# Who issues the rows of maxima, and where the maxima and the values stand among the scores

## The chip, the cores and the metric

The kernel runs on the 8 cores of one Trainium2 chip. The cores do not talk to each other: each computes 256 of the 2048 output rows, and four cores share one of the two batch entries. The metric is the device time of the slowest core in microseconds (us). Five engines of a core work side by side, each through its own list of instructions: TensorE (PE; its weight loads are PEld), VectorE (DVE), ScalarE (ACT), GpSimd (POOL) and SyncE (SP), which here only issues DMA transfers. They meet through semaphores: an instruction counts one up, another engine waits for a count.

## What is computed

Two transformer layers over `x` of 2 x 1024 x 256 (float32), each with modulated layer norms. The change lies in the softmax attention of the first layer: 16 heads of 16 columns, each with 16 rotary columns beside them.

```python
k = jnp.concatenate([k_c, k_rb], axis=-1)
q = jnp.concatenate([q_c, q_rb], axis=-1)
scores = jnp.einsum('bhsd,bhtd->bhst', q, k) / math.sqrt(HEAD_DIM)
attn = jax.nn.softmax(scores, axis=-1)
ctx = jnp.einsum('bhst,bhtd->bhsd', attn, v_c)
```

After it come an output projection, 32 experts of which each token takes 8, a second layer with linear attention, and 8 experts with a shared one. These are untouched by the change.

## The kernel before

**The loop.** Each core computes keys and values for all 1024 tokens of its batch entry, and queries in two chunks of 512 (the attention of all 1024 tokens is needed by the second layer). The 16 heads are in 4 groups (G = 4) of 4 heads (HG = 4). One group with one chunk of queries is a half; there are 8 halves (HALVES), h = 0 to 7. A half has 8 steps, one for each tile of 128 keys, r = 0 to 7, so there are 64 steps, n = 8h + r. A step is, on TensorE, four scores (one per head, line 865, 128 x 512 each; here s0 to s3) and the values of the step before, `values(n - 1)` (line 879, 8 matmul records: 4 heads side by side in bank 3; here V). ScalarE takes the exponential of each score (line 631; here e0 to e3). The scores stand in three banks of PSUM in turn, so score k waits until the exponential of score k - 3 is done (`free_slot`, line 837).

**The maxima.** The softmax subtracts a maximum for each query, and the scores take it as a 97th row of the contraction: row 96 of the queries' stack `qst` holds the maxima, row 96 of the keys' stack holds -1. It is found ahead, by a cheaper matmul in float16: a maximum (`maximum`, line 785; matmul line 793, two matmuls at once, of 32 rows each; here M) fills a pair of banks, and VectorE reduces it (line 1255). Two pairs alternate, so maximum e waits for the reduction of e - 2. 16 maxima make one half's. The 112 maxima that do not come ahead of the loop, and the two last projections of queries and keys (line 757), fill slots among the scores (`slots_after`, line 301): 2 or 3 in each of steps 0 to 49, one in step 50, none from step 51 on. Steps 1, 2 and 3 hold three maxima each; step 6 the two projections and one maximum.

**The row of maxima.** In step r = 6 of half h TensorE transposes the maxima of half h + 1 (line 853; here T), behind the values and the slots of the step. ScalarE copies them out of PSUM into `mT` (line 578, in `max_row`) and issues the transfer of `mT` into row 96 of `qst` itself (line 582). The first score of the next half waits for that transfer (`mrow_ld`, line 864), and so does the next write to `mT` (line 575). Row 0 comes ahead of the loop; rows 1 to 7 are made in steps 6, 14, 22, 30, 38, 46 and 54.

**SyncE.** Its list in this phase: the loads of the stacks of the four groups (line 342; that of group 3 waits for rows 0 and 1, line 364), the four transfers of the sums of the first chunk (`load_sums(0)`, line 345, once ScalarE has copied the context of half 3, line 589, in step 32), three of its reciprocals (`load_reciprocals(0)`, line 352, once VectorE has them, steps 36 to 39), and the same for the second chunk behind the loop.

**Other work in the loop.** In steps r = 0 ScalarE copies the context of the half that has ended (line 589). TensorE spreads the reciprocals in steps 50 and 51 (line 885), runs the output projection of the first chunk in steps 52 and 53 (line 889, behind the second and the fourth score), transposes the normalised rows in step 56 (line 742), and computes router logits in step 58 (line 898).

Of the kernel before, what the change touches and what calls it, by code (L numbers as in the profile page):

```python
# [28 lines left out]
CH = 512  # L29
# [3 lines left out]
G, HG = 4, 4  # L33
# [15 lines left out]
HALVES = 2 * G  # L49
# [15 lines left out]
def build(nc, a, out):  # L65
    with ExitStack() as ctx:
# [28 lines left out]
        kst, qst = stacks[:, :, 0], stacks[:, :, 1]  # L95
# [12 lines left out]
        mT = part(O_HT + 6144, CH, F16)[0:HG]  # L108
# [103 lines left out]
        def ctx_cols(g, lo, n):  # L212
# [24 lines left out]
        max_ready, max_free, m_ready, mps_ready, mT_ready, mrow_ld = (  # L237
            sem("max_ready"), sem("max_free"), sem("m_ready"), sem("mps_ready"), sem("mT_ready"), sem("mrow_ld"))
# [62 lines left out]
        def slots_after(n, i):  # L301

            def taken(m):
                first = min(m, FIRST)
                return min(BEFORE + first * SLOTS_FIRST // FIRST + (m - first) * RATE // (5 * HG), len(slots))
            of_step = range(taken(n * HG), taken((n + 1) * HG))
            return {1: of_step[0:1], 3: of_step[1:2], HG: of_step[2:]}.get(i, ())

        def unit(u):

# [16 lines left out]
        @block.sync  # L327
        def _(sp):
            sp.dma_start(cT[:, :], a["cT"]).then_inc(ld_c, 16)

            sp.dma_start(wmod[:, 0, :, 0:2 * D], a["wmod0"][:, :, 0:2 * D]).then_inc(ld_mod[0], 16)
            sp.dma_start(x[:, CT:NT, :], a["x"][CH:S, :].rearrange("(n p) d -> p n d", p=P)).then_inc(ld_x[1], 16)
            sp.wait_ge(ld_up, 3 * 16)
            sp.dma_start(wmod[:, 0, :, 2 * D:6 * D], a["wmod0"][:, :, 2 * D:6 * D]).then_inc(ld_mod[1], 16)
            sp.dma_start(wmod[:, 1], a["wmod1"]).then_inc(ld_mod[2], 16)
            for dst, src in ((bd[:, :], a["bd"]), (bd8[:, :], a["bd8"])):
                sp.dma_start(dst, src).then_inc(ld_const, 16)

            def load_stack(g, k):

                for i in range(HG):
                    sp.dma_start(stacks[k * QK:(k + 1) * QK, g, :, i, :],
                                 key_and_query(g, i, k)).then_inc(stack_ld[g], 16)

            def load_sums(c):

                sp.wait_ge(pv_copied, G * (c + 1))
                for g in range(G):
                    sp.dma_start(sums[32 * g:32 * (g + 1), c, :],
                                 ctx_cols(g, c * CH, CH)[DH:P:32, :]).then_inc(ld_sums[c], 16)  # L350

            def load_reciprocals(c):
                sp.wait_ge(rsum_ready, c + 1)
                for k in range(3):
                    sp.dma_start(rT[k * H:(k + 1) * H, c, :], sparts[:, c, k, :]).then_inc(ld_rT[c], 16)

            for g in range(G):
                sp.wait_ge(hi_done, 4 * (g + 1))
                if g == 2:

                    sp.wait_ge(gps_ready, 2)
                    sp.wait_ge(row_copied, 3)
                if g == 3:
                    sp.wait_ge(mrow_ld, 2 * 16)
                load_stack(g, 0)
                sp.wait_ge(lo_done, 4 * (g + 1))
                load_stack(g, 1)
                load_stack(g, 2)
                if g == 0:

                    sp.wait_ge(row_copied, 3)
                    sp.dma_start(mod[:, :, :].rearrange("p l m -> p (l m)")[:, 4:16],
                                 mod_row).then_inc(ld_modcols, 16)

            load_sums(0)
            load_reciprocals(0)
            load_sums(1)
            load_reciprocals(1)
            sp.wait_ge(wT_ready, NC)
            sp.dma_start(routing_d, wT).then_inc(st_routing, 16)  # L380
            sp.wait_ge(st_routing, 16)
            sp.wait_ge(moe[0]["wb_ready"], NF0)
            for j in range(NF0):
                if j == BKV_AT:
                    sp.wait_ge(w_split, PAIRS0 + PAIRS1)
                    sp.dma_start(bkv, a["bkv1"]).then_inc(ld_bkv, 16)
                if j >= AHEAD:
                    sp.wait_ge(moe[0]["wgu_done"], NF0 + j - AHEAD + 1)
                e0, e1 = j * P // I0, (j * P + P - 1) // I0
                cut = e1 * I0 - j * P  # L390
                for p0, p1, e in ((0, cut, e0), (cut, P, e1)):
                    sp.dma_start(wbc[p0:p1, j % AHEAD, :],
                                 routing_d[e:e + 1, :].to_broadcast([p1 - p0, CH])).then_inc(ld_wbc[j % AHEAD], 16)
            sp.wait_ge(moe[0]["down_done"], NC * NF0)
            for dst, s_ in ((wo1[:, :, :], a["wo1"]), (bo1, a["bo1"])):
                sp.dma_start(dst, s_).then_inc(ld_l1, 16)
            sp.wait_ge(x_new, 2 * NT + 2 * NO)
            sp.dma_start(out.rearrange("(n p) d -> p n d", p=P), x[:, 0:NO, :]).then_inc(out_done, 16)
            sp.wait_ge(out_done, 16)
# [103 lines left out]
        def _(act):  # L503
# [67 lines left out]
            def max_row(h):  # L571

                act.wait_ge(mps_ready, h + 1)
                if h:
                    act.wait_ge(mrow_ld, h * 16)
                else:
                    act.wait_ge(latps_ready, 2 * NC)
                nc.scalar.activation(mT, bank[row_slot(h) % 3][0:HG, 0:CH // 2].bitcast(F16),  # L578
                                     ACT.Copy).then_inc(mT_ready, 1)
                q, g = divmod(h, G)  # L580
                act.wait_ge(mT_ready, h + 1)
                act.dma_start(qst[96:97, g, :, q * CH:(q + 1) * CH], mT).then_inc(mrow_ld, 16)

            def copy_context(h):

# [39 lines left out]
            for n in range(STEPS):  # L625
                h, r = divmod(n, NT)
# [99 lines left out]
        def _(pe):  # L726
# [70 lines left out]
            def fill_slot(e):  # L797

                if e >= 2:
                    kind, *at = slots[e - 2]  # L800
                    if kind == "project":
                        pe.wait_ge(lo_done, 2 * (2 * at[0] + at[1] + 1))
                    elif kind == "values":
                        pe.wait_ge(v_done, CT * (at[0] + 1))
                    else:
                        pe.wait_ge(max_free, at[0] + 1)
                kind, *at = slots[e]
                if kind == "project":
                    project(pair(e), *at)
                elif kind == "values":  # L810
                    project_values(pair(e), *at)
                else:
                    maximum(pair(e), *at)
# [91 lines left out]
            for e in range(BEFORE):  # L905
# [3 lines left out]
                if slots[e][0] == "maximum" and slots[e][1] in BESIDE:  # L909

                    n, k = divmod(BESIDE.index(slots[e][1]), KT)
# [29 lines left out]
            for n in range(STEPS):  # L941
                h, r = divmod(n, NT)
                if n == 0:
                    pe.wait_ge(ld_minus[0], 16)
                if n == 2 * NT:
                    pe.wait_ge(ld_minus[1], 16)
                for i in range(HG):
                    score(h, r, i)
                    if n == 0:
                        keep_clock(up16[0][:, 0, :], 3, 2)  # L950
                    for e in slots_after(n, i):
                        fill_slot(e)
                    if i % 2 and n in (OUT0, OUT0 + 1):
                        if n == OUT0 and i == 1:
                            pe.wait_ge(norm_done, G)
                            pe.wait_ge(wos_ready, G)
                        t = 2 * (n - OUT0) + i // 2
                        out_proj(t, 4 + t)
                    if i % 2 and n == LOGITS0:
                        if i == 1:  # L960
                            pe.wait_ge(ld_gw, 48)
                        logits(1, 0, gw0, E0, 6, i // 2, 2)
                if n:
                    values(n - 1)
                for e in slots_after(n, HG):
                    fill_slot(e)
                if r == ROW_AT and h < HALVES - 1:
                    max_transposes(h + 1)

                if n in (SPREAD0, SPREAD0 + 1):  # L970
                    if n == SPREAD0:
                        pe.wait_ge(max_free, MAXIMA)
                        pe.wait_ge(ld_selB, 16)
                        pe.wait_ge(ld_rT[0], 48)
                    for g in range(2 * (n - SPREAD0), 2 * (n - SPREAD0) + 2):
                        spread(0, g, 4 + g)
                if n == TR0:
                    norm_tr(1, 0)
# [734 lines left out]
```

## Time and profile before

| | |
|---|---|
| median of 3 runs | 545.01 us (543.16 to 545.12) |
| the profiled execution's own time | 544.51 us |
| its span, slowest core (core 4) | 542.5 us; the 8 cores 538.4 to 542.5 |
| granted TensorE clock, mean of the cores | 0.987 to 0.992 of full speed |
| busy: PE, DVE, ACT, POOL | 94%, 67%, 48%, 31% of the span |
| the loop of 64 steps | 56.8 us (first score) to 258.3 us |

The 2.0 us between the span and the execution's own time lie around the first and the last instruction. The busy times are shares over the whole span; what bounds the loop is read in the order of time, from which matmul starts when. A matmul's record of 0.39 us overlaps the next: two scores that follow each other without a wait start 0.21 us apart, so starts and not ends are compared. In the timeline, a record that merges several instructions gives the time from the first start to the last end, and "idle before" names what ended the engine's idle time.

### The profile page before, as it was taken

Reading aid. Unit: us, or ns where it says so; the run is one execution under the profiler, and the core shown is the slowest. Engines: PE = TensorE matmul, PEld = TensorE weight load, DVE = VectorE, ACT = ScalarE, POOL = GpSimd, SP = SyncE. Lnnn points to the kernel's source line nnn. Section 1 sums busy time; section 2 is a strip of 40 time slices with the busy share of each in tenths; the row PEclk is TensorE's granted clock in tenths of the full one; section 3 lists DMA queues with packets and bytes.
Section 4 is the critical chain, followed back from the end, with each engine's and each line's share of the span. In section 5 each row is a group of like instructions: output and inputs, shape, how many; then the busy total and the mean of one; then the engine's idle time right before and its main releaser. Section 6 shows DMA issues by size and latency. Waiting matters only on the chain.

```text
span 542.5 us, 7901 instructions; the slowest of 8 cores (538.4 to 542.5 us)
## 1 busy us (share of the span) xinstructions
PE 508.6 (94%) x2945; PEld 238.0 (44%) x2945; DVE 364.2 (67%) x614; ACT 262.5 (48%) x484; POOL 170.6 (31%) x295
## 2 busy tenths in 40 slices
PE   8889999999999999988999999999999999987896
PEld 4323222222222222531455666656565565645574
DVE  4678898888889997355555368676664555584554
ACT  3523677776777767387422142532442163322531
POOL 4502950000000355849992039993000000020000
PEclk9989999999999999999999999999999999988899
DMA  5753645300000030313331003224322122000000
GB/s 158 210 145 90 145 99 156 78 0 2 0 2 3 5 118 1 117 60 116 120 118 62 1 0 117 70 106 103 79 62 62 52 60 68 10 30 0 2 1 19
DMA packets 15733, 35.89 MB, mean 66 GB/s; under 512 B 3966, under 2 KB 5726, under 8 KB 15468
## 3 DMA queue, kind: packets, MB, share of 16 engines
q1 hardware_dynamic: 11376, 17.49, 12.8%
q0 software_dynamic: 3584, 17.29, 9.8%
q10 hardware_dynamic: 736, 0.62, 0.5%
q8 instruction: 23, 0.38, 0.3%
q14 instruction: 14, 0.11, 0.1%
HBM read 28.62 MB, written 0.33 MB: 53 GB/s over the span
## 4 chain that ended last, share of the span: by engine, by line
PE 73%; DVE 14%; ACT 6%; DMA 3%; issue 2%; ACTq 1%; SPq 0%; DVEq 0%
PE psum L1033 24%; PE psum L1106 11%; PE psum L879 10%; PE psum L865 10%; DVE mpart L1255 6%; PE psum L793 5%; PE psum L889 3%; ACT shared L631 2%; DMA x<-in_x 2%; PE psum L985 1%; PE psum L748 1%; PE psum L1056 1%; DVE arena L1247 1%; ACT arena L578 1%; DVE st L1190 1%
## 5 line engine op out<-in xcount | busy, mean ns | idle before, releaser
L1255 DVE TENSOR_REDUCE mpart<-psum 128x2 f16<-128x1024 f32 x128 | 150.2, 1218 | 19.9 <-PE psum L793 18.9
L631 ACT ACTIVATE shared<-psum 128x512 f32<-128x512 f32 x256 | 132.8, 604 | 48.9 <-PE psum L865 48.8
L1033 PE MATMUL psum<-arena 128*128 128x512 f16 (+1 forms) x720 | 154.4, 361 | 1.2 <-DVE shared L1506 0.7
L677 ACT ACTIVATE shared<-psum 128x512 f32<-128x512 f32 (+1 forms) x60 | 33.2, 554 | 141.5 <-PE psum L1033 141.3
L1506 DVE TENSOR_TENSOR shared<-psum,shared 128x512 f32<-128x512 f32 (+1 forms) x56 | 36.6, 653 | 95.0 <-PE psum L1033 91.5
L1033 PEld LDWEIGHTS psum<-arena 128*128 128x128 f16 x720 | 70.6, 99 | 61.7 <-issue 1.7
L865 PE MATMUL psum<-arena 97*128 97x512 f16 x256 | 82.3, 386 | 9.7 <-ACT shared L631 8.9
L470 POOL CAST arena<-stage 128x256 f16<-128x256 f32 x114 | 41.9, 414 | 149.9 <-PE psum L879 118.2
L1106 PE MATMUL psum<-arena,shared 128*128 128x256 f16 x648 | 80.6, 273 | 1.1 <-DVE shared L1418 0.9
L474 POOL TENSOR_TENSOR arena<-stage,arena 128x256 f16<-128x256 f32 x114 | 78.0, 714 | 1.6
L1106 PEld LDWEIGHTS psum<-arena,shared 128*128 128x128 f16 x648 | 62.3, 98 | 20.2 <-DVE shared L1418 2.1
L879 PE MATMUL psum<-shared,arena 128*32 128x512 f32 x512 | 68.2, 604 | 0.1
L865 PEld LDWEIGHTS psum<-arena 97*128 97x128 f16 x256 | 19.8, 97 | 77.6 <-ACT shared L631 56.7
L793 PE MATMUL psum<-arena 32*128 32x512 f16 x256 | 49.7, 389 | 2.5 <-DVE mpart L1255 1.2
L1418 DVE TENSOR_TENSOR shared<-arena,shared 128x512 f16<-128x512 f32 (+1 forms) x60 | 42.4, 707 | 1.9 <-ACT shared L670 1.9
L670 ACT ACTIVATE shared<-arena 128x512 f16<-128x512 f32 (+1 forms) x60 | 34.8, 579 | 5.5 <-DVE arena L1524 5.5
L793 PEld LDWEIGHTS psum<-arena 32*128 32x128 f16 x256 | 11.9, 91 | 57.8 <-DVE mpart L1255 31.0
L495 POOL TENSOR_TENSOR arena<-arena,gate 128x256 f32<-128x256 f32 x2 | 1.9, 945 | 105.4 <-DMA arena<-in_bo 105.4
L818 PE MATMUL psum<-arena 128*128 128x512 f16 (+1 forms) x79 | 21.5, 417 | 1.4 <-DVE arena L1184 1.4
L1524 DVE TENSOR_TENSOR arena<-psum,shared 128x512 f32<-128x512 f32 (+1 forms) x32 | 19.7, 615 | 0.5 <-PE psum L1056 0.5
L1524 DVE TENSOR_TENSOR arena<-onehot,shared 128x512 f32<-128x512 f32 x24 | 16.4, 684 | 1.3 <-DMA onehot<-routing_d 1.3
L879 PEld LDWEIGHTS psum<-shared,arena 128*32 128x32 f32 x512 | 10.1, 108 | 15.5 <-ACT shared L631 11.8
(172 smaller groups left out, 405.9 us busy)
## 6 DMA issues: line engine op xcount, KB each, us to landing
stage<-in_w_moe POOLq DMA_DIRECT2D x19, 768.0 KB, 5.2
arena<-arena SPq DMA_DIRECT2D x48, 128.0 KB, 2.7
onehot<-routing_d SPq DMA_DIRECT2D x16, 192.0 KB, 3.1
onehot<-routing_d SPq DMA_DIRECT2D x16, 128.0 KB, 3.0
arena<-in_wmod SPq DMA_DIRECT2D x1, 1536.0 KB, 13.2
arena<-in_wmod SPq DMA_DIRECT2D x1, 1024.0 KB, 7.5
onehot<-routing_d SPq DMA_DIRECT2D x16, 64.0 KB, 2.9
onehot<-in_onehot POOLq DMA_DIRECT2D x1, 768.0 KB, 7.9
```

What stands on the lines that cost most here:

```text
L470: ins = v.tensor_copy(w_h[:, k, o], src[:, k, o])
L474: ins = v.tensor_tensor(w_l[:, k, o], src[:, k, o], w_h[:, k, o], ALU.subtract)
L631: nc.scalar.activation(probs[:, r % 2, i, :], bank[score_slot(h, r, i) % 3], ACT.Exp, scale=DH ** -0.5).then_inc(exp_done, 1)
L793: ins = mm(ps[:, o * CH:(o + 1) * CH], srcq[rows, g, 0, q * CH + t * P:q * CH + (t + 1) * P], srck[rows, g, 0, kh * CH:(kh + 1) * CH], sta ...
L865: mm(bank[slot % 3], kst[0:97, g, i, r * P:(r + 1) * P], qst[0:97, g, i, q * CH:(q + 1) * CH], start=True, stop=True).then_inc(s_ready, 1)
L879: ins = mm(bank[3][32 * i:32 * i + 32, :], vals[:, r, c:c + 32], probs[:, r % 2, i, :], start=(r == 0), stop=(r == NT - 1))
L1033: ins = mm(bank[b][:, 0:w], W[:, j, wh, o:o + P], h[:, k, cols], start=(n == 0), stop=(n == len(terms) - 1))
L1106: ins = mm(bank[t // 2][:, (t % 2) * D:(t % 2 + 1) * D], act_h[:, tau % 4, t * P:(t + 1) * P], W[:, jw, wh, 2 * D:3 * D], start=(j == 0 an ...
L1255: v.tensor_reduce(mpart[:, h % 2, kh, t * HG + 2 * j:t * HG + 2 * j + 2], ps.rearrange("p (o s) -> p o s", o=2), AX.X, ALU.max).then_inc(m ...
L1418: v.tensor_tensor(alo[:, tau % 4, 0:w], wgu[:, tau % 2, 0:w], ahi[:, tau % 4, 0:w], ALU.subtract).then_inc(s["a_ready"], 1)
L1506: v.tensor_tensor(gu[:, e, 0:w], bank[4][:, 0:w], sil[:, e, 0:w], ALU.mult).then_inc(s["u_read"], 1)
L1524: v.tensor_tensor(wgu[:, e, 0:w], weight, gu[:, e, 0:w], ALU.mult).then_inc(s["wgu_done"], 1)
```

## The change

Three things change. (1) SyncE, not ScalarE, issues the transfers of rows 2 to 7 of the maxima; rows 0 and 1 stay with ScalarE. In SyncE's list rows 2, 3 and 4 stand behind the last load of the stacks, row 5 between the sums and the reciprocals of the first chunk, rows 6 and 7 behind these reciprocals. ScalarE no longer waits for its own copy of these rows. (2) In a step with slots, the first slot moves from behind the second score to behind the first: score, slot, score, score, score, slot, values, rest, where it was score, score, slot, score, score, slot, values, rest. (3) In a step without slots (51 to 63) the values of the step before stand behind the third score and not behind the fourth. No instruction is added or removed but ScalarE's six waits and SyncE's six.

```diff
-            return {1: of_step[0:1], 3: of_step[1:2], HG: of_step[2:]}.get(i, ())
+            return {0: of_step[0:1], 3: of_step[1:2], HG: of_step[2:]}.get(i, ())
+
+        def in_step(n):
+
+            return any(slots_after(n, i) for i in range(HG + 1))
...
+            def load_max_row(h):
+
+                q, g = divmod(h, G)
+                sp.wait_ge(mT_ready, h + 1)
+                sp.dma_start(qst[96:97, g, :, q * CH:(q + 1) * CH], mT).then_inc(mrow_ld, 16)
+
+            for h in range(2, G + 1):
+                load_max_row(h)
             load_sums(0)
+            load_max_row(5)
             load_reciprocals(0)
+            for h in range(6, HALVES):
+                load_max_row(h)
             load_sums(1)
...
                 q, g = divmod(h, G)
-                act.wait_ge(mT_ready, h + 1)
-                act.dma_start(qst[96:97, g, :, q * CH:(q + 1) * CH], mT).then_inc(mrow_ld, 16)
+                if h < 2:
+                    act.wait_ge(mT_ready, h + 1)
+                    act.dma_start(qst[96:97, g, :, q * CH:(q + 1) * CH], mT).then_inc(mrow_ld, 16)
...
                     for e in slots_after(n, i):
                         fill_slot(e)
+                    if i == 2 and n and not in_step(n):
+                        values(n - 1)
...
-                if n:
+                if n and in_step(n):
                     values(n - 1)
```

## Rows read from the trace of the kernel before

**Rows 1.** The page's chain that ended last, shares of the span by engine.
```profile
PE 73%; DVE 14%; ACT 6%; DMA 3%; issue 2%; ACTq 1%; SPq 0%; DVEq 0%
```

**Rows 2.** Busy time by stretch, core 4: stretch, length, engines with counts, PEclk, DMA, GB/s.
```profile
75.90:157.50 81.60, 77.98 (x459) 19.56 (x456) 69.58 (x65) 59.58 (x115) 3.93 (x6) 1.00 0.19 48
```

**Rows 3.** Timeline of PE, step 34: start, length, engine, line, operation, count, idle before.
```profile
163.18 0.60 PE L865 MATMUL psum<-arena 97*128 97x512 f16 x2
163.71 0.39 PE L793 MATMUL psum<-arena 32*128 32x512 f16 x2
164.03 0.67 PE L865 MATMUL psum<-arena 97*128 97x512 f16 x2
164.64 0.39 PE L793 MATMUL psum<-arena 32*128 32x512 f16 x2
164.96 1.07 PE L879 MATMUL psum<-shared,arena 128*32 128x512 f32 x8
165.95 0.60 PE L865 MATMUL psum<-arena 97*128 97x512 f16 x2
```

**Rows 4.** Timeline of ACT, a copy of the context and an ordinary step.
```profile
160.40 0.60 ACT L589 ACTIVATE arena<-psum 128x512 f32<-128x512 f32 x1 [0.36 <-PE psum L879]
...
166.44 2.06 ACT L631 ACTIVATE shared<-psum 128x512 f32<-128x512 f32 x4 [0.71 <-PE psum L865]
```

**Rows 5.** Timeline of all engines in step 31, where row 4 of the maxima leaves.
```profile
153.45 0.61 PE L865 MATMUL psum<-arena 97*128 97x512 f16 x2
153.56 0.59 ACT L578 ACTIVATE arena<-psum 4x512 f16<-4x512 f16 x1 [0.53 <-PE psum L853]
...
154.17 0.60 ACTq L582 DMA_DIRECT2D arena<-arena  x1
...
154.31 0.39 PE L865 MATMUL psum<-arena 97*128 97x512 f16 x1
...
154.88 2.06 ACT L631 ACTIVATE shared<-psum 128x512 f32<-128x512 f32 x4 [0.73 <-PE psum L865]
...
155.53 0.39 PE L865 MATMUL psum<-arena 97*128 97x512 f16 x1 [0.83 <-ACT shared L631]
```

**Rows 6.** Timeline, row 1's issue and the load of group 3's stack that waits for it.
```profile
82.13 0.61 ACTq L582 DMA_DIRECT2D arena<-arena  x1
...
83.91 4.21 SPq L342 DMA_DIRECT2D arena<-arena  x4
```

**Rows 7.** Timeline of SP, what it issues in the loop behind the stacks.
```profile
161.02 2.43 SPq L349 DMA_DIRECT2D sums<-arena  x4
180.53 1.89 SPq L355 DMA_DIRECT2D wt_place<-sparts  x3
```

**Rows 8.** The page's DMA issues, the stack loads: KB each, median us to landing.
```profile
arena<-arena SPq DMA_DIRECT2D x48, 128.0 KB, 2.7
```

**Rows 9.** Timeline of PE, a step without maxima (step 60) and the next.
```profile
247.37 0.82 PE L865 MATMUL psum<-arena 97*128 97x512 f16 x3
248.50 0.39 PE L865 MATMUL psum<-arena 97*128 97x512 f16 x1 [0.32 <-ACT shared L631]
248.82 1.06 PE L879 MATMUL psum<-shared,arena 128*32 128x512 f32 x8
249.82 0.82 PE L865 MATMUL psum<-arena 97*128 97x512 f16 x3
```

**Rows 10.** Timeline of PE in step 52, and in step 55, where row 7 leaves.
```profile
218.68 1.99 PE L889 MATMUL psum<-wsel,arena 128*128 128x256 f32 x8 [0.63 <-DVE arena L1310]
...
233.91 0.39 PE L865 MATMUL psum<-arena 97*128 97x512 f16 x1 [0.93 <-ACT shared L631]
```

**Rows 11.** Timeline of DVE at the loop's start and in step 6, differences behind projections.
```profile
56.34 2.48 DVE L1247 TENSOR_TENSOR arena<-psum,arena 128x512 f16<-128x512 f32 x4 [3.41 <-ACT arena L561]
...
80.27 1.29 DVE L1247 TENSOR_TENSOR arena<-psum,arena 128x512 f16<-128x512 f32 x2 [0.67 <-ACT arena L561]
```

**Rows 12.** Timeline of PE, a maximum that waits for VectorE (three such, 65.01 to 71.80).
```profile
65.01 0.39 PE L793 MATMUL psum<-arena 32*128 32x512 f16 x2 [0.20 <-DVE mpart L1255]
```

## The prediction

> **What bounds the kernel now.** I read first the chain that ended last, by engine [rows 1]: TensorE holds 73% of it, and ACT's own queue, in which its transfers are issued, appears with 1%. Then busy time by stretch [rows 2]: in the loop TensorE is busy 78.0 of 81.6 us at a granted clock of 1.00, so no part of this stretch is at the lower clock. VectorE is busy 69.6 and ScalarE 59.6: neither is the bound over the whole stretch, but either may end single waits. Which ones is read from the starts in the timeline.
>
> An ordinary step with two maxima [rows 3]: s0 starts at 163.18, the next step's s0 at 165.95, a period of 2.77 us. Its parts, start to start: s0 to s1 0.21 (two scores in a record of 0.60, one being 0.39), s1 to M 0.32, M to s2 0.32, s2 to s3 0.28 (record 0.67 less 0.39), s3 to M 0.33, M to V 0.32, V to the next s0 0.99. Only s2 to s3 is longer than its kind, 0.28 for 0.21: s3 waits for e0. e0 starts 0.49 after s0 (166.44 behind 165.95) [rows 3, 4], and s3 starts 1.13 after s0, so 0.65 lies between the start of an exponential and the score that it lets go. The step is therefore a closed ring: s0, 0.49, e0, 0.65, s3, 0.33, M, 0.32, V, 0.99, s0: 2.78. ScalarE's idle 0.71 per step [rows 4] is a result of that ring, not a reserve that could be filled. Whatever delays e0 delays the step; whatever moves about between s0 and s3 costs nothing as long as it fits into 1.14.
>
> In steps 7, 15, ..., 55 something does delay e0 [rows 5]. Behind s0 (153.45) ScalarE copies the row of maxima (153.56 to 154.15), issues the transfer (154.17, 0.60) and starts e0 at 154.88, 1.43 after s0 instead of 0.49. s3 follows at 155.53, again 0.65 behind e0, with TensorE idle for 0.83. This is the wait that the first part of the change goes at.
>
> **Part 1, the rows on SP.** Removed from ScalarE: six issues. Without one, e0 follows the copy as an exponential follows the copy of the context: 160.89 behind 160.40, 0.49 (its row starts at 160.40; four exponentials in 2.06 with 0.60 for the last give the same spacing, 0.49) [rows 4]. So e0 starts at 0.11 + 0.49 = 0.60 after s0, s3 at 0.60 + 0.65 = 1.25 and not 2.08: **0.83 less per row** at most. s2 waits for the copy too, but starts at 0.86 anyway. VectorE doesn't take the time back: it is busy 69.6 of 81.6 us [rows 2], which is 2.36 of a step of 2.77, and the step with a row is then still 1.25 + 0.33 + 0.32 + 0.99 = 2.89 long. I take 0.82, since M, s1, s2 need 1.06 of the 1.25 and leave room. Five rows (2 to 6) lie in steps with maxima: -4.1. Row 7 lies in step 55, where s3 idles 0.93 [rows 10] against 0.32 in a step without a row [rows 9]: -0.6. Row 1 stays as it is.
>
> Two weighed sentences, by themselves. The Trainium skill (DMA: Bandwidth & Descriptors, "Issuing engines are not separate DMA queues") says that starting transfers from another engine saves only the issuing sequencer's time, which is usually small against the transfer; by that alone the six rows would give 6 x 0.60 = 3.6 us. The rows here show a saving of 0.83 for an issue of 0.60, since the engine's restart (0.11 behind the issue) goes with it, and show it on the path and not beside it; the trace decides for 0.82.
>
> **Does the row still land in time?** It is needed by s0 of the step behind, 2.89 after this s0 in the changed kernel. SP can issue it when the copy ends, 0.70, plus waking: in the rows for ACT 0.02 (154.15 to 154.17), for SP behind the context's copy 0.02 as well (161.00 to 161.02) [rows 4, 5, 7]. That leaves 2.17 for issue and flight. Row 1, issued at 82.13, let SP go on at 83.91, 1.78 later [rows 6]: room 0.39. Bounds: 1.78 from that row, and 2.7, the median of SP's stack loads of 128 KB [rows 8], which would cost 0.53 in each of five steps, 2.7 in sum. I take 1.78: same bytes, same places, an idle queue. Row 7 is needed later still. What is queued on SP: rows 2 to 4 stand behind the last stack loads, whose first projections are done in step 6 (four issued from 83.91 in 4.21, eight more to follow) [rows 6], eight steps ahead of row 2; row 5 (step 38) stands behind four sums issued from 161.02 in 2.43, in step 32, and rows 6 and 7 (steps 46, 54) behind the reciprocals of 180.53 in step 39 [rows 7]. The reciprocals in turn stand behind row 5, which is copied at the end of step 38, ahead of them. Nobody is blocked.
>
> **Part 2, the first slot behind s0.** Some 44 ordinary steps. The new order s0, M, s1, s2 costs 0.32 + 0.32 + 0.21, then 0.21 to s3: 1.06, and s3 waits for e0 until 1.14. A lone M between scores costs the same wherever it is, since the number of changes between the two kinds stays. e1 is late by some 0.15, which nobody awaits, as s1 of the next step comes long after. So: 0 per step. VectorE gets the first maximum 0.21 earlier, and its idle time grows elsewhere. Exceptions, each a cost: in step 0 the first slot must wait for VectorE's differences of the projections before (four from 56.34 in 2.48, the second done at 57.7) where it would stand at 57.4: 0.3. In step 6 the first slot is a projection of 1.3 us that keeps s1 and so e1 to e3, the copies of the second projection behind them and its differences (80.27) [rows 11] later: up to 0.3, taken 0.2. Gain on the other side: nowhere taken; three maxima wait 0.20 for VectorE in steps 1 to 3 [rows 12], where the period of 3.39 is three reductions, whatever their places. Sum: +0.5, bounds -1.2 (all such waits gone, 0.2 x 3 and some 0.6 of smaller ones) and +5.3 (rival below).
>
> **Part 3, values behind s2 in steps 51 to 63.** The step now [rows 9]: 247.37 to 249.82, 2.45: s0, 0.49, e0, 0.65, s3, 0.32, V, 0.99, s0. Changed: s2, 0.32, V, 0.99, s3, 0.49, e3, 0.65, s2: 2.45 again. Three banks in turn don't know which score is the first of a step; the ring is merely cut at another place. At the edges: in step 51 the values start without waiting for s3's bank, so the spreads come 0.4 earlier, and the projection that waits for them (idle 0.63) [rows 10] moves along; at the end the last score stands behind values(62), +0.5. Net 0, bounds -0.8 and +0.5.
>
> **Sum.** -4.1 - 0.6 + 0.5 + 0 = -4.2 us. The later stages hang on the loop's end and move with it. Against the profiled execution (544.51) this is 540.3; that execution lies 0.5 below the median of the runs shown (545.01), from which it would be 540.8. I forecast **540.5**.
>
> **The rivals.**
> - *Crowding before s3* (chance 0.12). If M between s0 and s1 costs more than a record shows, for instance because s1's weights can no longer be loaded under s0, the 1.06 passes 1.14. With 0.2 more it is 1.26: +0.12 x 44 = +5.3, which eats the gain: 545.6. Against: M to score is 0.32 in all places of rows 3. For: s0 and M have not stood side by side.
> - *Row lands late, slower* (0.05). A transfer from SP's queue that takes L from issue to use costs L - 2.17 at the first score of the next half, and the saving of 0.82 is gone at L = 2.99. With L = 3.5: +1.33 x 5 = +6.7 against -4.7, and +0.5: 547.0. Against: 1.78 in rows 6; for: SP's median of 2.7 in rows 8, though for 128 KB.
> - *The row's stall isn't the issue's* (0.05). If e0 is held by something else that is over at the same time, nothing of part 1 comes: 545.0. Against: the gap of 0.11 between the issue's end and e0.
> - *Even spacing pays* (0.12). The waits for VectorE vanish (-1.2) and the edges of part 3 give their -0.8 with step 0 and 6 free: 540.3 - 2.0 - 0.5 = 537.8.
> - *The forecast*, 0.66: 539 to 542.3.
>
> **How the numbers follow.** A measurement of this kernel tells about 0.5% (2.7 us) from no change: faster is below 542.3. Faster: 0.66 + 0.12 less 0.03 for the forecast's own edge, 0.75. Within: crowding, the stall that stays and that edge, 0.19. Slower 0.06. The range of 8 in 10 leaves out half of each end: 537.6 to 543.8.
>
> **What would show it.** In the timeline of the changed kernel: in steps 15, 23, 31, 39, 47 e0 0.60 behind s0 and s3 1.25 behind it, idle 0.1 to 0.2 and not 0.83 (part 1); no wait for a transfer before the first score of a half (landing); ordinary steps of 2.77 with records s0 alone, M, then three scores, s3 1.14 behind s0 (part 2); steps of 2.45 from 53 on (part 3); the loop of 201.5 us 4 to 5 us shorter. I am wrong if ordinary steps have another length than 2.77, since each 0.1 there is 4.4 us.

## The result, and the profile after

The change makes the kernel faster by half a per cent: 541.79 us in the median of 13 runs (539.06 and more) against 545.02 of 13, a ratio of 0.9949 with an interval of 0.9927 to 0.9970, or -2.8 us (the two medians differ by 3.2). Forecast were 540.5 and a range of 537.6 to 543.8. The executions with one die at a lower clock are left out of all ratios below, and since this leaves a few kernels with one or two executions, the experiments are judged by the length of the loop in their profiled one.

The cores of the kernel after (span, mean granted clock), where those of before spread from 538.4 to 542.5:

```profile
core 0: 534.5 us, clock 0.990
...
core 3: 538.8 us, clock 0.981
```

The page's chain that ended last, shares by engine; it answers to [rows 1]:

```profile
PE 78%; DVE 13%; ACT 4%; issue 2%; DMA 2%; ACTq 0%; DVEq 0%
```

TensorE has 5 points more of the chain and ScalarE with its issues 3 less. Busy time by stretch of core 4 of before, over its whole loop (stretch, length, busy PE, PEld, DVE, ACT, POOL with counts, granted clock, DMA share, GB/s):

```profile
56.80:258.30 201.50, 190.59 (x1100) 52.82 (x1100) 159.13 (x194) 144.81 (x279) 70.40 (x122) 1.00 0.21 59
```

and the same view of the kernel after:

```profile
57.40:253.50 196.10, 190.38 (x1101) 53.28 (x1102) 160.14 (x194) 148.46 (x280) 70.80 (x122) 1.00 0.23 60
```

TensorE does the same work, 190.6 and 190.4 us by its records; its idle time fell from 10.9 to 5.7. That is all the change does. From the first score to the end of the last values the loop takes 201.6 before and 195.8 after (195.7 to 196.1), on every core at full clock: **-5.7 to -5.8 us**, and the time fell by 2.8. Both the larger gain in the loop and the smaller one in the time need their explanation.

**A step with a row.** TensorE, core 4, step 31, in which row 4 of the maxima leaves; it answers to [rows 5]:

```profile
152.13 0.39 PE L881 MATMUL psum<-arena 97*128 97x512 f16 x1
152.45 0.39 PE L809 MATMUL psum<-arena 32*128 32x512 f16 x2
152.77 0.97 PE L881 MATMUL psum<-arena 97*128 97x512 f16 x3
153.68 0.39 PE L809 MATMUL psum<-arena 32*128 32x512 f16 x2
153.99 1.07 PE L895 MATMUL psum<-shared,arena 128*32 128x512 f32 x8
```

All engines of the same core in the same step:

```profile
152.73 2.05 ACT L647 ACTIVATE shared<-psum 128x512 f32<-128x512 f32 x4
...
152.85 0.57 SPq L383 DMA_DIRECT2D arena<-arena  x1
```

e0 starts 0.60 behind s0 (152.73 behind 152.13) where it was 1.43, as forecast. s3 is the last of three scores whose record ends at 153.74; one takes 0.39, so it starts at 153.35, 1.22 behind s0; 1.25 was forecast and 2.08 was before. From values to values the five steps with rows 2 to 6 measure, on core 0, 3.89, 3.90, 3.92, 3.90 and 4.35 before and 3.06, 3.07, 3.06, 3.06 and 3.50 after: -4.2 in sum. The 0.83 is more than the issue's 0.60: with it go the 0.02 ahead of it, the 0.11 behind it [rows 5] and 0.10 more, since e0 now follows the copy's start by 0.49, while the issue had to wait for the copy's end (0.59).

**An ordinary step**, TensorE of core 4, step 34 (the last line is the next step); it answers to [rows 3]:

```profile
163.78 0.39 PE L881 MATMUL psum<-arena 97*128 97x512 f16 x1
164.10 0.39 PE L809 MATMUL psum<-arena 32*128 32x512 f16 x2
164.42 0.89 PE L881 MATMUL psum<-arena 97*128 97x512 f16 x3
165.24 0.39 PE L809 MATMUL psum<-arena 32*128 32x512 f16 x2
165.56 1.06 PE L895 MATMUL psum<-shared,arena 128*32 128x512 f32 x8
166.56 0.39 PE L881 MATMUL psum<-arena 97*128 97x512 f16 x1
```

Again 2.78. M starts 0.32 behind s0 and s1 0.32 behind M; s3 (164.42 + 0.89 - 0.39 = 164.92) stands 1.14 behind s0, at the moment that the ring allows and not later. Steps 1 to 3 are 3.39 as before.

**Does the row land in time?** All engines of core 4, step 47, where row 6 leaves:

```profile
199.03 0.39 PE L881 MATMUL psum<-arena 97*128 97x512 f16 x1
199.14 0.59 ACT L593 ACTIVATE arena<-psum 4x512 f16<-4x512 f16 x1 [0.87 <-PE psum L869]
...
199.75 0.64 SPq L383 DMA_DIRECT2D arena<-arena  x1
...
200.89 1.06 PE L895 MATMUL psum<-shared,arena 128*32 128x512 f32 x8
...
202.01 0.38 PE L881 MATMUL psum<-arena 97*128 97x512 f16 x1
```

SP issues the row 0.02 behind the copy. The next half's first score starts 1.12 behind the values where 0.99 to 1.00 is usual, and 2.26 behind the issue; on core 0 it stands 2.35 behind the issue, and from values to values it is 2.97 for 2.78. Four of the eight cores wait so at row 6 (2.26 to 2.35). On the four others the score stands 2.14 to 2.15 behind the issue, as at rows 2, 3 and 5 on every core, and nothing is waited for (row 4, behind a third maximum: 2.46). Row 7 is later still on this core: its issue is at 228.29, its first score at 230.60, 2.31 behind, with 0.57 of idle time that ends with the transfer, and 2.70 from values to values. On the seven other cores row 7's score stands only 1.84 to 1.88 behind the issue, and values to values are 2.40, the length without a wait. So 1.84 to 1.88 us from issue to use is enough in most cases, but single rows 6 and 7 need 2.26 to 2.35. What delays these is open: in the 2.31 us of row 7 the DMA engines of core 4 are busy for a share of 0.60, but on core 6, where row 7 is in time, for 0.56 of the same stretch, and in row 6's for 0.02.

**A step without maxima**, TensorE of core 4, steps 61 and 62; it answers to [rows 9]:

```profile
245.30 0.39 PE L881 MATMUL psum<-arena 97*128 97x512 f16 x1 [0.26 <-ACT shared L647]
245.62 1.06 PE L895 MATMUL psum<-shared,arena 128*32 128x512 f32 x8
246.62 0.82 PE L881 MATMUL psum<-arena 97*128 97x512 f16 x3
247.70 0.39 PE L881 MATMUL psum<-arena 97*128 97x512 f16 x1 [0.26 <-ACT shared L647]
```

The values stand behind the third score, the wait is the third's, and a step is 2.40 long where it was 2.45. ScalarE's exponentials of the same core, from the one of the last score of step 61 on:

```profile
247.04 2.07 ACT L647 ACTIVATE shared<-psum 128x512 f32<-128x512 f32 x4 [0.33 <-PE psum L881]
```

That score, the first of the three from 246.62, starts behind the values, and its exponential starts 0.42 behind it, where e0 stood 0.49 behind s0. The score that it lets go starts at 247.70, 0.66 behind. That makes the step shorter; why the exponential starts sooner here is not shown.

### The profile page after: what moved, and what is told of

Its sections match the earlier page's. It is cut to its first block, busy times and chain, and to the rows that moved or that the text cites. A ratio compares the mean times of both kernels' runs of the same rounds, so it can differ in the third digit from the quotient of the medians.

```text
span 538.8 us, 7901 instructions; the slowest of 8 cores (534.5 to 538.8 us)
## 1 busy us (share of the span) xinstructions
PE 510.9 (95%) x2945; PEld 239.8 (45%) x2945; DVE 364.7 (68%) x614; ACT 266.1 (49%) x484; POOL 170.1 (32%) x295
## 4 chain that ended last, share of the span: by engine, by line
PE 78%; DVE 13%; ACT 4%; issue 2%; DMA 2%; ACTq 0%; DVEq 0%
PE psum L1051 25%; PE psum L1124 12%; PE psum L881 11%; PE psum L895 11%; PE psum L809 6%; DVE mpart L1273 5%; PE psum L905 3%; DVE arena L1265 1%; DMA x<-in_x 1%; PE psum L1003 1%; PE psum L764 1%; PE psum L1074 1%; ACT shared L647 1%; PE psum L758 1%; DVE st L1208 1%
## 5 line engine op out<-in xcount | busy, mean ns | idle before, releaser
L647 ACT ACTIVATE shared<-psum 128x512 f32<-128x512 f32 x256 | 137.4, 600 | 41.3 <-PE psum L881 40.6
L895 PEld LDWEIGHTS psum<-shared,arena 128*32 128x32 f32 x512 | 10.1, 108 | 16.7 <-ACT shared L647 12.1
```

The source lines that it names most:

```text
L647: nc.scalar.activation(probs[:, r % 2, i, :], bank[score_slot(h, r, i) % 3], ACT.Exp, scale=DH ** -0.5).then_inc(exp_done, 1)
L895: ins = mm(bank[3][32 * i:32 * i + 32, :], vals[:, r, c:c + 32], probs[:, r % 2, i, :], start=(r == 0), stop=(r == NT - 1))
```

## The experiments

Each kernel is an edit of the kernel after or before. "Loop" is the time from the first score to the end of the last values, on cores at full clock: 201.6 before, 195.8 after.

**e1, the rows alone.** The kernel after without parts 2 and 3:

```diff
-            return {0: of_step[0:1], 3: of_step[1:2], HG: of_step[2:]}.get(i, ())
+            return {1: of_step[0:1], 3: of_step[1:2], HG: of_step[2:]}.get(i, ())
...
-                    if i == 2 and n and not in_step(n):
-                        values(n - 1)
...
-                if n and in_step(n):
+                if n:
```

> Part 1 alone: SP issues rows 2 to 7, slots and values stay where they were. Loop from the first score to the end of the last values: 201.6 us before, 195.8 with the whole change. My theory (the rows carry nearly all of it): 5 x 0.86 + 0.7 less, loop 196.6. Rival (the order carries what the prediction missed, 1.6 us and more): loop 197.5 or longer. If the stall in steps 15, 23, 31, 39, 47 were not the issue's: 201.

Loop 196.3, **-5.3**. The five rows with maxima beside them give 0.83 to 0.86 each, 4.2, and step 24, behind one of them, 0.30 more: there e0 had started 0.78 behind s0 before and starts 0.48 behind it now. Row 7 gives 0.82 to 0.85, and not the 0.6 taken.

**e2, the slot alone**, an edit of the kernel before:

```diff
-            return {1: of_step[0:1], 3: of_step[1:2], HG: of_step[2:]}.get(i, ())
+            return {0: of_step[0:1], 3: of_step[1:2], HG: of_step[2:]}.get(i, ())
```

> Part 2 alone: the first slot behind the first score, rows issued by ScalarE, values behind the fourth score. My theory (the ring through e0 and s3 sets the step, not the place of the maximum): ordinary steps stay 2.77, loop 201.6 plus 0.1, less 0.5 for the maxima that no longer wait for VectorE: 201.2. Rival (crowding before s3): steps of 2.8 to 2.9, loop 203 to 206. Rival (even spacing pays): loop below 200.5.

Loop 201.6: **nothing**. Step 0 is 0.16 longer on core 0, 0.14 to 0.24 over the cores (0.3 was charged), step 6 as long as it was (0.2 was charged), and step 22 is 0.16 shorter, where a wait for VectorE is gone.

**e3, the values alone**: the kernel before with the third part of the diff.

```diff
+                    if i == 2 and n and not in_step(n):
+                        values(n - 1)
...
-                if n:
+                if n and in_step(n):
```

> Part 3 alone: values behind the third score in steps 51 to 63. As predicted (the ring is only cut elsewhere, net 0): loop 201.6 and steps of 2.45. After the changed kernel's trace (steps of 2.40, exponential 0.42 and not 0.48 behind its score): 10 x 0.05 less, loop 201.0. Rival (part 3 pays where the output projection stands, steps 51 to 55): 200.5 or less.

Loop 200.65, **-0.95**; ratio 1.0003 [0.9963, 1.0044], too coarse to see it. Where it comes from is read from places that all kernels share. Start times on TensorE, core 0, counted from the start of `values(49)`:

| | before | e1 | e3 | after |
|---|---|---|---|---|
| first block of the output projection | 5.76 | 5.75 | 5.37 | 5.37 |
| transposition for row 7 | 18.61 | 18.60 | 17.95 | 17.95 |
| transposes of step 56 | 24.77 | 23.94 | 23.51 | 23.12 |
| the last values, `values(63)` | 44.42 | 43.60 | 43.44 | 43.05 |

The 0.39 ahead of the first block is the 0.4 that the prediction saw. 0.27 more come until row 7's transposition, not traced further. Then e3 takes 5.56 from there to the transposes of step 56 for 6.16: with the values between s2 and s3 this stretch, in which ScalarE still issues row 7, loses 0.60 of the 0.83 that the issue costs. 0.28 is lost again by the end (19.93 from the transposes to the last values for 19.65), though five steps are 2.40: the one behind the router's logits takes 2.78 for 2.46, and the last values wait 0.69 for the last exponential. In the full change row 7's stall can be taken only once: this stretch gives 0.83 by e1, 0.60 by e3, and 0.99 (5.17 for 6.16) by both. **The overlap of 0.44 explains why the parts (-5.3, 0, -0.95) don't add up to -5.8.**

**e4, the rows late.** How near is the landing? SP issues a second transfer of the same row, to a scratch in DRAM, ahead of each row (its end is waited for behind the kernel's last transfer):

```diff
                 sp.wait_ge(mT_ready, h + 1)
+                sp.dma_start(late_d, mT).then_inc(ld_late[h % 2], 16)
                 sp.dma_start(qst[96:97, g, :, q * CH:(q + 1) * CH], mT).then_inc(mrow_ld, 16)
```

> The changed kernel, and ahead of each of the six rows SP issues one more transfer of the same 4 KB into a scratch tensor, which makes the row's own issue some 0.6 us later. Theory (rows land with almost no room: row 6 made TensorE wait 0.12, row 7 0.57): nearly all of the 0.6 is waited, in each of the six rows, less the step's third maximum where there is one: loop 195.8 + 3.0 = 198.8, waits for the transfer named in the trace before s0 of steps 16, 24, 32, 40, 48, 56. Rival (room of 0.39 as predicted): 0.25 each, loop 197.0.

The extra issue is short (0.24 to 0.32), so the rows leave only 0.3 to 0.37 later. Loop 196.5 to 196.7 on the four cores at full clock, **+0.6 to +0.8**. All engines of core 0, step 15 with row 2:

```profile
106.41 0.32 SPq L385 DMA_DIRECT2D late_d<-arena  x1
106.78 0.69 SPq L386 DMA_DIRECT2D arena<-arena  x1
...
108.72 0.38 PE L886 MATMUL psum<-arena 97*128 97x512 f16 x1
```

1.94 from issue to first score, which starts 0.16 later than usual behind the values. On these cores the score of row 2 stands 1.90 to 1.94 behind the issue, those of rows 3 and 5 1.84 to 1.87. The lateness costs 0.12 to 0.16 at row 2, at most 0.03 at rows 3 and 5, nothing at row 4, all of it at row 6 (3.16 to 3.27 from values to values, for 2.78 to 2.97 in the kernel after), and 0.1 to 0.2 at row 7 (0.4 on one core). Of the reserve of 0.39 that the prediction saw, 0.2 is there at row 2, 0.3 at rows 3 and 5, and none to rely on at row 6.

**e5, the kernel after again**, no edit.

> The changed kernel once more, beside the next three, for the stretches outside the loop. In its first profile the eight cores spent 283.6 us on average behind the loop (282.5 to 284.3), those of before 282.3 (280.2 to 284.1). If the change itself lengthens the work behind the loop (rival), the mean is 283.2 to 284 again; if the cores' clock outside the loop varies from execution to execution (theory), it lies between 282 and 283 on cores at full clock in the loop. Loop 195.8 in either case.

Ratio 0.9933 [0.9906, 0.9959]. Loop 195.8 on six cores, 197.3 and 198.8 on two. What lengthens one of them, TensorE of core 5 at the end of step 7, where row 1 leaves, still issued by ScalarE:

```profile
84.21 0.39 PE L881 MATMUL psum<-arena 97*128 97x512 f16 x1 [0.70 <-ACT shared L647]
84.53 0.41 PE L809 MATMUL psum<-arena 32*128 32x512 f16 x2
84.87 1.94 PE L895 MATMUL psum<-shared,arena 128*32 128x512 f32 x8
```

and the same core by stretches (granted clock third from the end):

```profile
84.00:86.00 2.00, 1.79 (x11) 0.39 (x11) 1.80 (x2) 1.62 (x4) 1.15 (x2) 0.69 0.09 22
86.00:88.00 2.00, 2.00 (x8) 0.34 (x5) 0.28 (x2) 0.56 (x1) 0.00 (x0) 0.50 0.88 178
...
90.00:92.00 2.00, 2.00 (x11) 0.16 (x3) 1.08 (x1) 0.29 (x2) 0.00 (x0) 0.60 0.98 271
```

Behind an idle time of 0.70 the values take 1.94 instead of 1.06: the clock has fallen from 1.00 to 0.50 (2.4 to 1.2 GHz), and it comes back around 91.6. In the profiled execution of before core 2 shows such a fall at the same place, behind 0.84 of idle time and for half as long. In e5 core 3 falls there too, at 84.4 and for half as long; the six other cores have this idle time and keep their clock.

**e6, two maxima together**: would fewer changes between the two kinds of matmul pay?

```diff
-            return {0: of_step[0:1], 3: of_step[1:2], HG: of_step[2:]}.get(i, ())
+            return {0: of_step[0:2], HG: of_step[2:]}.get(i, ())
```

> The changed kernel with both of the first two maxima of a step behind the first score: score, maximum, maximum, score, score, score, values. Theory (the ring s0, e0, s3, maximum, values): the maximum leaves the stretch behind s3, an ordinary step takes max(1.14, 0.32 + 0.21 + 0.32 + 0.21 + 0.21) + 0.32 + 0.99 = 2.58 instead of 2.77; VectorE then becomes the bound around steps with three maxima, which give some of it back: loop 188 to 192. Rival (VectorE's two pairs block, the second maximum waits for the reduction of the one before it in every step): step 2.77 or longer, loop 196 or more.

Ratio 1.0 [0.9975, 1.0026] to before; loop 196.2, and 202.6 to 204.0 on three cores with a stretch at the lower clock. TensorE of core 0, an ordinary step with two maxima:

```profile
94.15 0.39 PE L881 MATMUL psum<-arena 97*128 97x512 f16 x1
94.48 0.45 PE L809 MATMUL psum<-arena 32*128 32x512 f16 x4
94.86 0.82 PE L881 MATMUL psum<-arena 97*128 97x512 f16 x3
95.61 1.06 PE L895 MATMUL psum<-shared,arena 128*32 128x512 f32 x8
96.61 0.39 PE L881 MATMUL psum<-arena 97*128 97x512 f16 x1
96.93 0.78 PE L809 MATMUL psum<-arena 32*128 32x512 f16 x4
```

The first of these steps is 2.46 long: in the record of 0.45 the second maximum starts 0.06 behind the first. In the next it stands 0.39 behind it, for its pair of banks isn't free, and that step has 2.78. From 94.91 on VectorE works without a pause, 1.23 for each of five reductions:

```profile
94.91 6.14 DVE L1273 TENSOR_REDUCE mpart<-psum 128x2 f16<-128x1024 f32 x5 [0.42 <-PE psum L809]
```

Steps 1 to 3 rise from 3.39 to 3.97, 3.78 and 3.79. TensorE's gain ends at VectorE: 188 to 192 were expected, and the rival came, that the second maximum waits for a reduction, in every other step. On core 2 the clock falls behind an idle time of 0.81 in step 0 and stays down for some 20 us (granted clock third from the end):

```profile
57.00:59.00 2.00, 1.18 (x5) 0.27 (x5) 2.00 (x5) 1.49 (x4) 1.92 (x2) 1.00 0.01 4
61.00:79.00 18.00, 17.50 (x59) 3.18 (x57) 9.64 (x9) 7.71 (x14) 13.34 (x15) 0.50 0.57 142
```

**e7, row 1 on SP too**, an edit of the kernel after, `load_max_row` standing above:

```diff
                     if g == 3:
+                        load_max_row(1)
                         sp.wait_ge(mrow_ld, 2 * 16)
...
-                if h < 2:
+                if h < 1:
```

> The changed kernel with row 1 issued by SP as well, ahead of the load of group 3's stack. Theory (each issue on ScalarE costs the step 0.84): the stall of 0.70 in step 7 goes, loop 195.8 - 0.7 = 195.1. If SP is late there, as its queue holds the stack loads of group 2 (rival): no change or a wait for the transfer before s0 of step 8.

Step 7 falls from 4.36 to 3.55, loop 195.1 (195.7 on core 4, where row 6 stands 2.98 ahead of its score, 0.77 of it idle time). Ratio 0.9856 [0.9836, 0.9875], from two executions. All engines of core 0, step 7:

```profile
82.12 0.39 PE L882 MATMUL psum<-arena 97*128 97x512 f16 x1
82.23 0.59 ACT L594 ACTIVATE arena<-psum 4x512 f16<-4x512 f16 x1 [0.53 <-PE psum L870]
...
82.72 2.19 ACT L648 ACTIVATE shared<-psum 128x512 f32<-128x512 f32 x4
...
82.89 0.72 SPq L347 DMA_DIRECT2D arena<-arena  x1
```

**e8, e7 and e6 together.**

> e6 and e7 together: the sum of the two, loop 187.5 to 191.5; time 5 to 8 us under the changed kernel, if nothing behind the loop gives it back.

Ratio 0.998 [0.9946, 1.0014]; loop 196.0, far from the 187.5 to 191.5 expected, since e6's gain isn't there; on three cores 198.9 to 203.8 with a stretch at the lower clock.

**e9, e7 again**, since its ratio was that of two executions, and **e10, e9 without part 2**, to see whether the slot moves the time by way of the clock.

```diff
-            return {0: of_step[0:1], 3: of_step[1:2], HG: of_step[2:]}.get(i, ())
+            return {1: of_step[0:1], 3: of_step[1:2], HG: of_step[2:]}.get(i, ())
```

> e7 once more, for its time: rows 1 to 7 issued by SP, the rest as in the changed kernel. Theory (the stall in step 7 not only costs 0.7, it also stands right ahead of the fall of TensorE's clock that some cores show there): loop 195.1, no core at a lower clock between 84 and 92 us, slowest core 1 to 3 us under the changed kernel's, ratio to before 0.985 to 0.990. Rival (the two undisturbed runs of e7 were lucky): ratio 0.992 to 0.995, like the changed kernel.

> e9 without part 2: the first slot stands behind the second score again. Theory (part 2 is worth nothing: +0.13 in step 0, -0.16 in step 22): loop 195.1 again, same time as e9 within 0.3%. Rival (part 2 relieves or crowds the ring once the rows are away): loop off by more than 0.5.

e9 0.9908 [0.9876, 0.9940], loop 195.0, and 198.4 on core 7, whose clock falls at 237.3, 2.2 behind an idle time of 0.65; e10 0.9906 [0.9874, 0.9939], loop 194.9. e9's ratio lies between the range of its theory (0.985 to 0.990) and that of its rival (0.992 to 0.995) and decides for neither. Part 2 does nothing here either, and the 0.9856 of e7 did not come again. 0.7 us of loop are 0.13% of the time; e9's ratio lies 0.25% below e5's, inside both intervals, so that row 1 on SP also saves time by way of the clock is not shown.

**e11, two together where VectorE has room**, an edit of e9: only from step 9 on, and only in steps of two maxima behind a step that held two as well.

```diff
-            return {0: of_step[0:1], 3: of_step[1:2], HG: of_step[2:]}.get(i, ())
+            together = n > 8 and len(of_step) == 2 and taken(n * HG) - taken((n - 1) * HG) == 2
+            return {0: of_step[0:1 + together], 3: of_step[1 + together:2], HG: of_step[2:]}.get(i, ())
```

> e9 with both maxima behind the first score, but only from step 9 on and only in steps of two maxima that follow another of two, so that no maximum waits for the reduction of a third one. Theory (VectorE was the bound in e6, through the third maxima and the start): ordinary pairs of steps alternate 2.45 and 2.78, 2.61 on average for 2.77, some 27 steps: loop 195.1 - 4.3 = 190.8, or 192 if the step with three then waits more. Rival (what is gained in one step is waited for in the next with three): loop 195 to 196.

Loop 193.0, -2.0 to e9 and about half of what was expected; ratio 0.9896 [0.9862, 0.9929], median 539.38 against 545.83 beside it. The loop is the shortest of all; by the ratio it can't be told from e9. It is faster than before, and by its median of 539.38 ahead of after's 541.79, on another chip, where before stood 0.8 higher. TensorE of core 0, two such steps:

```profile
100.41 0.39 PE L883 MATMUL psum<-arena 97*128 97x512 f16 x1
100.73 0.39 PE L811 MATMUL psum<-arena 32*128 32x512 f16 x2
101.28 0.39 PE L811 MATMUL psum<-arena 32*128 32x512 f16 x2 [0.17 <-DVE mpart L1275]
101.60 0.82 PE L883 MATMUL psum<-arena 97*128 97x512 f16 x3
102.36 1.06 PE L897 MATMUL psum<-shared,arena 128*32 128x512 f32 x8
103.35 0.39 PE L883 MATMUL psum<-arena 97*128 97x512 f16 x1
...
104.81 1.07 PE L897 MATMUL psum<-shared,arena 128*32 128x512 f32 x8
```

The first waits 0.17 for VectorE and takes 2.94, the next 2.46: 2.70 on average for 2.78, as VectorE's two reductions of 1.2 each leave little less.

## Why the prediction was right or wrong

The time lay in the range and 1.3 above the forecast, faster by just over the 0.5% that can be told. That it came so near is in part luck: the loop gained 1.5 more than the forecast, and 2.9 of its gain did not reach the time.

- **The ring** held. s0, e0, s3, M, V, s0 stayed 2.77 to 2.78 with another order inside it, and the stall of part 1 was the issue's: e0 at 0.60 and s3 at 1.22 (0.60 and 1.25 forecast).
- **Rows 2 to 6**: -4.1 forecast, -4.2 measured, and 0.3 more in step 24, which was not seen. **Row 7**: -0.6 forecast, -0.85 in e1. The Trainium skill (DMA: Bandwidth & Descriptors, "Issuing engines are not separate DMA queues") holds that such a move saves only the sequencer's issue time. By that and the issues of 0.60 in the rows, an estimate, 3.6 us were to be had; e1 shows 5.3, so here the trace shows more: the restart and the delay behind it count as well.
- **Landing**: a step that failed is "1.78, an idle queue, room 0.39". From issue to use it is 1.84 to 1.94 at rows 2, 3 and 5 made late (e4) and in most cases of row 7, and 2.26 to 2.35 at row 6 on four cores and at row 7 on one, against "no wait for a transfer before the first score of a half". In the kernel after this costs 0 to 0.2 at row 6 and 0.3 on one core at row 7, and e4 shows that 0.2 to 0.3 is left at the others. The price in the forecast (nothing) was nearly right with a wrong reserve.
- **Part 2**: +0.5 forecast, 0 measured (+0.16, 0 and -0.16 in three places of core 0). The rival of crowding (+5.3) is refuted by e2: M costs 0.32 beside s0 too.
- **Part 3**: 0 forecast, -0.95 alone and -0.55 with the rows (43.05 for e1's 43.60 in the table). The edge was right (0.39 for 0.4). Missed was that values between s2 and s3 cover what keeps s3 waiting, in the step of row 7 (0.60), and that the ring isn't merely cut elsewhere: 2.40 for 2.45. The forecast's +0.5 at the end never stood alone; with the router's steps it is 0.28.
- **The loop** therefore became 5.7 shorter and not 4.2: 4.2 + 0.3 + 0.85 + 0.55, less the 0.2 of row 6 on core 0.
- **"The later stages hang on the loop's end and move with it"** is the step that failed most, for the time of the whole: of 5.7 us, 2.8 arrived. Behind the loop the cores take 282.3 in the mean before and 282.3 in e5 (283.6 in the first profile of after), so no stage takes the gain back. But the metric is the slowest of eight cores. Over the executions that the ratios rest on:

| | before (chip of e5) | e5 | before (chip of e9) | e9 | e11 |
|---|---|---|---|---|---|
| mean of the 8 cores' spans | 541.5 | 536.7 | 541.3 | 535.1 | 533.5 |
| mean of the slowest core's span | 544.4 | 540.5 | 543.7 | 538.7 | 537.7 |

The mean core gains 4.8 (541.5 less 536.7) of the loop's 5.7; the slowest 3.9 in e5, and the time 2.8 in the runs of the result. The slowest core stands 2.9 above the mean before and 3.8 in e5. An estimate of what a core loses to the lower clock is 1 less its mean granted clock, times its span: in the mean of the cores 6.8 us before and 8.0 in e5, on the core that loses most 10.1 and 11.5. The differences, 1.2 and 1.4, are near what the mean core (0.9) and the slowest (1.8) lack of the loop's 5.7, so by this estimate, from four executions of e5 and 18 of before beside it, most of the loss is the clock's. Why the runs of the result kept only 2.8 can't be read: no core's span of before is on record there but in its profiled execution.

Where the clock falls is seen only in the profiled executions. In the loop a fall costs single cores 1.5 to 3 us (197.3 and 198.8 in e5, 203.1 on core 2 of before), and in these profiles the change does not bring more of them there. In before, e2 and e3 five of 24 cores have one, and four of the five are in step 47, where ScalarE still issues row 6 and TensorE idles 0.82. In after and e5 two of 16 have one, both in step 7, where ScalarE still issues row 1. This is e2's core 4, step 47:

```profile
203.46 0.39 PE L865 MATMUL psum<-arena 97*128 97x512 f16 x1 [0.82 <-ACT shared L631]
...
204.09 1.83 PE L879 MATMUL psum<-shared,arena 128*32 128x512 f32 x8
```

Over whole executions the count goes the other way: 9 to 12% of the cores of after and e5 have a mean clock under 0.98, 0 to 3% of before, 10% of e3. Whether the change brings these is open: e11, with less idle time still, has 3%, e6 30%.

## What to carry to other kernels

Write the step down as a ring of start-to-start times and ask of a move whether it touches a link of it: taking an issue off the ring pays the issue, the restart and what they delay, and moving a small matmul about inside the slack pays nothing. An engine that is taken off the path hands the bound to the next one at once, here a transfer whose reserve was 0.2 to 0.3 us at most rows and nothing at one on half of the cores, and VectorE behind it, so measure the reserve by making the thing late on purpose. With eight cores and a metric of the slowest, a gain in one stage need not arrive whole: in this kernel half to three quarters of what the loop gained did (2.8 to 3.9 of 5.7, 5.0 of 6.6 in e9, 6.0 of 8.6 in e11).

## What the runs showed that was not expected

- An issue is not one price: 0.57 to 0.73 for the row into one partition of the stack, 0.24 to 0.32 for the same four rows to DRAM (e4).
- Two maxima in a row start 0.06 apart in e6, where a change from one kind to the other takes 0.32 against 0.21 between scores; a step with one change less was 2.46 for 2.78 as long as VectorE kept up.
- An idle time of 0.70 to 0.84 us on TensorE was followed at once by a fall from 2.4 to 1.2 GHz on single cores, for 6.8 us (e5, 84.8 to 91.6) and 20 us (e6), and on others with the same instructions it was not. With row 1 on SP this idle time in step 7 is gone, and none of the profiles of e7, e9 and e11 has a fall at that place; that the idle time brings the fall is suggested by this and not shown, as most cores idle and don't fall.
